# One graph layer with masked attention and a dense adjacency product: another order of evictions and context work in attention, and one weight prepared later

## The chip, the cores and the metric

The program runs on one core of a Trainium2 chip. The metric is the device time of one execution in microseconds; the figure for a kernel is the median of its runs. The kernel before took 2224.44 us (three runs, 2222.01 to 2225.31).

## What is computed

Inputs are x (4096 x 512), an adjacency matrix adj (4096 x 4096) of zeros and ones, key and value (4096 x 512 each), four 512 x 512 weights with their biases for the attention, and a weight with a bias for the second layer.

```python
h = relu(layernorm(x))
q, k, v = h @ Wq.T + bq, key @ Wk.T + bk, value @ Wv.T + bv
scores = (q @ k.T) / 64 * adj
scores = where(abs(scores) < 1e-5, -1e9, scores)
x = x + (softmax(scores) @ v) @ Wm.T + bm
h = relu(layernorm(x))
out = x + adj @ (h @ W1) + b1
```

## The kernel before

The kernel folds Wq with Wk and Wv with Wm, so that keys and values are used almost as they are loaded. Every matmul operand is held as a half-precision upper part and a half-precision lower part (what the upper part misses), and each product is the sum of three matmul passes: upper by upper, upper by lower, lower by upper. Every engine has its own instruction stream, written out by hand, and runs it strictly in that order; semaphores tie the streams together. SyncE issues all transfers, also in a written order.

Stages: the **start** (weights folded, x normalised in eight groups of four row tiles, queries made and stored to memory, keys turned, values multiplied), the **attention** (32 row tiles of 128 rows), the **support** (h @ W1 in eight groups), and the **adjacency product** (32 row tiles).

*Scales in the start.* Each operand's scale is a power of two made from the largest magnitude of the tensor. VectorE scans it (`tensor_reduce` into `mx`), GpSimd joins the 128 partitions (`partition_all_reduce`, L563, L573, L577), VectorE makes the power (`powers_below`). Ordinary operations and the all-reduce on GpSimd need different code: in the instruction order an `ISA` row stands wherever it changes. GpSimd also makes the lower parts of the queries (`lower_queries`, L566, four operations per group), which SyncE stores (`store_queries`, L356); ScalarE makes the next query parts only when the buffers are free of them (`q_lo`). W1 and the folded Wv/Wm (`w2`) are scanned together on VectorE (L1183), split into upper parts on ScalarE (L942) and lower parts on VectorE (L1192), and w1's parts are stored to memory and fetched back ahead of the support.

*A step of attention* (`attention_step`) works on two row tiles: the scores of tile t and the context of tile t - 1. TensorE makes eight score chunks of 512 columns, 12 matmuls each (L752), in four banks: chunk n needs the eviction of chunk n - 4. Then it makes the context in four quarters of 24 matmuls (L741), each of which needs its quarter of the probabilities, turned by a transposing transfer (`p_turned`).

VectorE evicts the chunks into the tile's 128 x 4096 buffer and multiplies with the adjacency (`evict_scores`, L1280). ScalarE takes magnitudes of two chunks at a time (L979), VectorE masks them and takes their maximum (`mask_chunk`, L1246 to L1250). After the last mask comes the shift (L1269 to L1274), then on ScalarE the exponentials with their sums (L986) and the upper parts (L998), on VectorE the lower parts (`lower_probs`, L1254). The upper and lower parts have two buffers for four quarters, so quarter m + 2 waits until quarter m is turned. At the end of the step VectorE adds the finished context to x (`first_x1`, L1290) and inverts the sum of the tile that was just exponentiated (`inverse_of_sum`). Row tile t - 2 is normalised in between (`normalise2`, L1308, which waits for the store of its x1; `lower_h2`, L1312).

SyncE in a step: store of x1, load of the next x tile, the transposition and store of an older tile's second layer input, the four probability transpositions, and the adjacency and query tile of two tiles ahead.

## Time and profile before

| | us |
|---|---|
| median of three runs | 2224.44 |
| the profiled execution | 2223.36 |
| span of its instructions | 2221.6 |
| TensorE busy | 2118.7 (95%) |
| VectorE busy | 1309.9 (59%) |
| ScalarE busy | 722.9 (33%) |
| GpSimd busy | 244.4 (11%) |
| mean granted TensorE clock | 0.986 of full speed |

The span is what the profiler sees from the first to the last instruction; the execution's own time is 1.8 us longer. A busy share is an average over all stages. TensorE is the busiest engine in each of them, so what counts is what it waits for and where. A line such as L752 stands for the instruction in the code above, for scores and evictions in every step alike. In timelines the times are microseconds from the span's start, and the bracket at a row's end is the time for which the engine stood idle before it, with what ended that idleness. PE is TensorE, PEld its weight loads, DVE is VectorE, ACT is ScalarE, POOL is GpSimd, SPq is the queue of SyncE.

### The profile page before, as it was taken

How to read it: one execution, taken by the hardware profiler on the slowest of the kernel's cores; microseconds unless marked ns; L12 is line 12 of the kernel's file. 1: busy time of each engine (PE TensorE's matmuls, PEld its weight loads, DVE VectorE, ACT ScalarE, POOL GpSimd, SP SyncE). 2: the span in 40 equal slices, each digit the busy share in tenths (PEclk: the TensorE clock that was granted, in tenths of full speed). 3: DMA queues.
4: the chain of work that ended last, by engine and by line, in shares of the span. 5: the costliest groups of instructions: out<-in, count | busy, mean ns of one | idle time of the engine just before them, and what ended most of it. 6: DMA issues, size and time to landing. Idle time of an engine off the chain costs nothing.

```text
span 2221.6 us, 25150 instructions
## 1 busy us (share of the span) xinstructions
PE 2118.7 (95%) x9736; PEld 970.7 (44%) x9736; DVE 1309.9 (59%) x1738; ACT 722.9 (33%) x922; POOL 244.4 (11%) x106
## 2 busy tenths in 40 slices
PE   8797899999999999999999999999999999999999
PEld 4444444444444444444444444444444444444444
DVE  4785556656666665666666566656663455555552
ACT  4785343343343334334333433443341200000000
POOL 0241000000000000000000000000000013333331
PEclk9899899999999999999999999999999999999999
DMA  6766447455436445643644464455447599999992
GB/s 217 261 231 176 125 103 175 109 123 156 118 101 144 142 109 123 157 117 101 144 142 109 120 157 116 102 137 151 109 82 259 161 263 267 265 264 264 265 266 64
DMA packets 532300, 360.82 MB, mean 162 GB/s; under 512 B 471840, under 2 KB 471840, under 8 KB 523808
## 3 DMA queue, kind: packets, MB, share of 16 engines
q1 hardware_dynamic: 532256, 360.24, 59.3%
q8 instruction: 27, 0.44, 0.1%
q14 instruction: 17, 0.14, 0.0%
HBM read 208.15 MB, written 34.60 MB: 109 GB/s over the span
## 4 chain that ended last, share of the span: by engine, by line
PE 35%; DMA 23%; DVE 19%; ACT 11%; issue 7%; SPq 5%; POOL 0%; DVEq 0%; ACTq 0%; POOLq 0%
PE ps L826 20%; DMA x_scr<-work_region 11%; DMA work_region<-work_region 10%; DVE work_region L1248 5%; ACT work_region L979 4%; PE ps L803 4%; PE ps L732 4%; ACT work_region L986 3%; DVE work_region L1246 3%; DVE work_region L1280 3%; SPq L442 3%; PE ps L752 2%; DVE rmax L1250 2%; PE ps L741 2%; DVE work_region L1254 2%
## 5 line engine op out<-in xcount | busy, mean ns | idle before, releaser
L752 PE MATMUL ps<-key_region,work_region 128*128 128x512 f16 x3072 | 678.3, 380 | 45.9 <-DVE work_region L1280 45.8
L741 PE MATMUL ps<-value_region,work_region 128*128 128x512 f16 x3072 | 668.3, 379 | 1.9 <-DMA work_region<-work_region 1.9
L752 PEld LDWEIGHTS ps<-key_region,work_region 128*128 128x128 f16 x3072 | 297.8, 98 | 417.4 <-DVE work_region L1280 65.3
L741 PEld LDWEIGHTS ps<-value_region,work_region 128*128 128x128 f16 x3072 | 300.5, 98 | 365.2 <-issue 3.2
L826 PE MATMUL ps<-key_region,value_region 128*128 128x512 f16 x2048 | 442.2, 379 | 0.0
L1254 DVE TENSOR_TENSOR work_region<-work_region 128x1024 f16<-128x1024 f32 x128 | 157.8, 1234 | 280.0 <-ACT work_region L998 280.0
L826 PEld LDWEIGHTS ps<-key_region,value_region 128*128 128x128 bf16 x2048 | 200.4, 98 | 241.6
L979 ACT ACTIVATE work_region<-work_region 128x1024 f32<-128x1024 f32 x128 | 135.2, 1056 | 337.0 <-DVE work_region L1280 336.2
L583 POOL TENSOR_TENSOR work_region<-work_region,b_b 128x512 f32<-128x512 f32 x32 | 66.8, 2088 | 1424.0 <-DMA work_region<-in_x_dram 1424.0
L1280 DVE SCALAR_TENSOR_TENSOR work_region<-ps,r_s,work_region 128x512 f32<-128x512 f32 x256 | 180.5, 744 | 17.3 <-DVE linv L1263 13.7
L986 ACT ACTIVATE work_region<-work_region,nbias,sc 128x1024 f32<-128x1024 f32 x128 | 158.4, 1238 | 90.4 <-DVE nbias L1274 90.4
L591 POOL TENSOR_TENSOR work_region<-work_region 128x512 f32<-128x512 f32 x32 | 134.1, 4192 | 381.8 <-DMA work_region<-x_scr 381.8
L998 ACT CAST work_region<-work_region 128x1024 f16<-128x1024 f32 x128 | 133.6, 1045 | 111.6 <-DMA work_region<-work_region 107.1
L1248 DVE TENSOR_TENSOR work_region<-work_region 128x1024 f32<-128x1024 f32 x128 | 158.8, 1241 | 4.4
L1250 DVE TENSOR_REDUCE rmax<-work_region 128x1 f32<-128x1024 f32 x128 | 156.2, 1220 | 4.4
L1246 DVE TENSOR_SCALAR work_region<-work_region,sc 128x1024 f32<-128x1024 f32 x128 | 103.9, 812 | 84.1 <-ACT work_region L979 84.1
L1383 DVE SCALAR_TENSOR_TENSOR work_region<-ps,sc,work_region 128x512 f32<-128x512 f32 x32 | 24.0, 751 | 214.3 <-PE ps L826 214.3
L1375 DVE SCALAR_TENSOR_TENSOR work_region<-work_region 128x4096 bf16<-128x4096 f32 x32 | 141.6, 4425 | 4.0
L1003 ACT ACTIVATE work_region<-work_region 128x512 f16<-128x512 f32 x32 | 20.1, 630 | 228.7 <-DVE work_region L1308 228.7
L732 PE MATMUL ps<-work_region 128*128 128x512 f16 x384 | 87.3, 386 | 0.5 <-DMA work_region<-value_region 0.5
L1308 DVE TENSOR_SCALAR work_region<-work_region,mv,rs 128x512 f32<-128x512 f32 x32 | 17.5, 546 | 100.2 <-DMA x_scr<-work_region 100.1
L1373 DVE CAST work_region<-work_region 128x4096 bf16<-128x4096 f32 x32 | 73.1, 2284 | 0.0
(126 smaller groups left out, 1113.0 us busy)
## 6 DMA issues: line engine op xcount, KB each, us to landing
work_region<-in_adj_dram SPq DMA_DIRECT2D x64, 2048.0 KB, 8.4
work_region<-in_L_gnn_value_dram SPq DMA_DIRECT2D x12, 1024.0 KB, 7.5
work_region<-in_x_dram SPq DMA_DIRECT2D x8, 1024.0 KB, 6.9
value_region<-in_L_gnn_key_dram SPq DMA_DIRECT2D x8, 1024.0 KB, 9.4
q_scr<-work_region SPq DMA_DIRECT2D x8, 1024.0 KB, 5.1
work_region<-q_scr SPq DMA_DIRECT2D x32, 256.0 KB, 8.1
work_region<-in_x_dram SPq DMA_DIRECT2D x32, 256.0 KB, 2.8
x_scr<-work_region SPq DMA_DIRECT2D x32, 256.0 KB, 8.4
```

Of the source, the lines that this page charges most:

```text
L732: last = pe.matmul(value_bank(v), value_T[TURNED_TO[g]][:, lh, v % GT, a, :], w2hl[:, a, rh, :], start=(n == 0), stop=(n == 3 * DB - 1))
L741: last = pe.matmul(bank(6 + b), pT[m][:, lh * (SC // P) + k, :], VV[:, (SC // P) * m + k, rh, :], start=(m == 0 and k == 0 and i == 0), st ...
L752: last = pe.matmul(bank(n % 4), qT[s[1]][:, lh, a, :], KT[:, rh, a, n * D:(n + 1) * D], start=(i == 0), stop=(i == 3 * DB - 1))
L826: last = pe.matmul(bank(b % 2), aT[:, b, m, :], SUP[:, m, h, :], start=(m == 0 and h == 0), stop=(m == NT - 1 and h == 1))
L979: act.activation(sizes, tt[s[1]][:, n * SC:(n + 1) * SC], ACT.Abs).then_inc(abs_made, 1)
L986: act.activation(chunk, chunk, ACT.Exp, bias=nbias[:, 2:3], scale=col(I_G), accum_out=rsum[:, n:n + 1]).then_inc(exp_made, 1)
L1246: dve.tensor_scalar(sizes, sizes, col(THR), col(BIG), ALU.is_lt, ALU.mult).then_inc(hidden_found, 1)
L1248: dve.tensor_tensor(wide, wide, sizes, ALU.add).then_inc(scores_masked, 1)
L1250: dve.tensor_reduce(rmax[:, m:m + 1], wide, AX_X, ALU.max).then_inc(max_chunk, 1)
L1254: dve.tensor_tensor(phl[:, m % 2, 1, :], T[:, m * SC:(m + 1) * SC], phl[:, m % 2, 0, :], ALU.subtract).then_inc(p_lo, 1)
L1280: dve.scalar_tensor_tensor(chunk, bank(n % 4), r_s[:, bass.ds(t, 1)], chunk, ALU.add, ALU.mult).then_inc(scores_scaled, 1)
L1375: dve.scalar_tensor_tensor(unequal, tt[b], 0.0, a_bf[:, b, :], ALU.add, ALU.not_equal, accum_out=miss[:, bass.ds(t, 1)]).then_inc(adj_comp ...
```

## The change

Attention, from the third row tile on:

- VectorE makes only lower parts 0 and 1 of a tile at the end of its step. Lower parts 2 and 3 and the inverse of the sum move into the next step, behind the evictions of chunks 1 and 2. Mask 0 stands behind the eviction of chunk 4, and masks 1 to 3 behind that of chunk 7, instead of one mask behind chunks 2, 4, 6 and 7.
- ScalarE makes all four exponentials before upper parts 2 and 3.
- TensorE makes the first context quarter between score chunks 5 and 6. For the last tile there are no scores, and the four quarters stand together.
- SyncE transposes quarters 2 and 3 of the tile before at the start of a step, right behind the store of x1, and loads the adjacency and query of the next tile behind them.

W1 is no longer prepared in the start. It is loaded into a free tile buffer in the last step, scanned, joined by a fourth all-reduce on GpSimd (ahead of the last `add_bias`), and split into its place right before the support. The copy in memory goes. In the start, w2 is scanned alone, its scale is made one group later, its upper part stands behind group 7's work on ScalarE, and its lower part at the end of VectorE's start. The all-reduce of key and value maxima moves ahead of the lower query parts of group 5.

TensorE, last rows of the written-out steps before the loop (context of tiles 0 and 1 on L741 before and L740 now; scores of tile 2 on L752 and L756). Before:

```order
L752 MATMUL ps<-key_region,work_region 128x512 x24
L741 MATMUL ps<-value_region,work_region 128x512 x96
L752 MATMUL ps<-key_region,work_region 128x512 x96
L741 MATMUL ps<-value_region,work_region 128x512 x96
L320 UNCONDITIONAL_BRANCH
```

Now:

```order
L756 MATMUL ps<-key_region,work_region 128x512 x24
L740 MATMUL ps<-value_region,work_region 128x512 x96
L756 MATMUL ps<-key_region,work_region 128x512 x72
L740 MATMUL ps<-value_region,work_region 128x512 x24
L756 MATMUL ps<-key_region,work_region 128x512 x24
L740 MATMUL ps<-value_region,work_region 128x512 x72
L320 UNCONDITIONAL_BRANCH
```

The scores of tile 2 are split 72 and 24 (chunks 0 to 5, 6 and 7), with the first quarter of tile 1's context between.

VectorE, beginning of the last step with scores (evictions write 128x512, lower parts 128x1024 from `work_region` alone, the mask is three operations ending in `rmax`, the normalisation goes through `rs`). Before:

```order
L1280 SCALAR_TENSOR_TENSOR work_region<-ps,r_s,work_region 128x512 x3
L1246 TENSOR_SCALAR work_region<-work_region,sc 128x1024
L1248 TENSOR_TENSOR work_region<-work_region 128x1024
L1250 TENSOR_REDUCE rmax<-work_region 128x1
L1303 RECIPROCAL rs<-rs 128x1
L1305 TENSOR_SCALAR rs<-rs 128x1
L1308 TENSOR_SCALAR work_region<-work_region,mv,rs 128x512
L1280 SCALAR_TENSOR_TENSOR work_region<-ps,r_s,work_region 128x512 x2
L1246 TENSOR_SCALAR work_region<-work_region,sc 128x1024
L1248 TENSOR_TENSOR work_region<-work_region 128x1024
L1250 TENSOR_REDUCE rmax<-work_region 128x1
```

Now:

```order
L1290 SCALAR_TENSOR_TENSOR work_region<-ps,r_s,work_region 128x512 x2
L1264 TENSOR_TENSOR work_region<-work_region 128x1024
L1290 SCALAR_TENSOR_TENSOR work_region<-ps,r_s,work_region 128x512
L1264 TENSOR_TENSOR work_region<-work_region 128x1024
L1269 TENSOR_REDUCE linv<-rsum 128x1
L1271 RECIPROCAL linv<-linv 128x1
L1273 TENSOR_SCALAR linv<-linv,sc 128x1
L1290 SCALAR_TENSOR_TENSOR work_region<-ps,r_s,work_region 128x512
L1313 RECIPROCAL rs<-rs 128x1
L1315 TENSOR_SCALAR rs<-rs 128x1
L1318 TENSOR_SCALAR work_region<-work_region,mv,rs 128x512
L1290 SCALAR_TENSOR_TENSOR work_region<-ps,r_s,work_region 128x512
```

The first mask went behind five evictions, and two lower parts and the sum's inverse (`rsum`, `linv`) came in between the first four.

GpSimd in the start (`gmx<-mx` is an all-reduce, `ISA` alone a change of code, `q_hi` the lower query parts). Before:

```order
L569 TENSOR_TENSOR work_region<-work_region 128x4x128 [waits q_hi] x4
L573 ISA
L573 ISA gmx<-mx 128x2 [waits weights_scanned]
L569 ISA
L569 TENSOR_TENSOR work_region<-work_region 128x4x128 [waits q_hi] x24
L577 ISA
L577 ISA gmx<-mx 128x2 [waits maxima_made]
L569 ISA
L569 TENSOR_TENSOR work_region<-work_region 128x4x128 [waits q_hi] x4
```

Now:

```order
L565 TENSOR_TENSOR work_region<-work_region 128x4x128 [waits q_hi] x4
L569 ISA
L569 ISA gmx<-mx 128x1 [waits w2_scanned]
L565 ISA
L565 TENSOR_TENSOR work_region<-work_region 128x4x128 [waits q_hi] x16
L573 ISA
L573 ISA gmx<-mx 128x2 [waits maxima_made]
L565 ISA
L565 TENSOR_TENSOR work_region<-work_region 128x4x128 [waits q_hi] x12
```

The second all-reduce shown stands behind 16 instead of 24 lower query parts, with 12 instead of 4 behind it.

The diff, cut to its core:

```diff
@@ SyncE, start and attention
-                if k == 1:
-                    sp.wait_ge(weight_product, 2 * DB + 2)
-                    sp.dma_start(w1_s, w1.rearrange("(a p) d -> p a d", p=P)).then_inc(w1_in, 16)
...
-            sp.dma_start(w1_scr, w1hl.rearrange("p a h d -> p (a h d)")).then_inc(w1_stored, 16)
...
+            turn_probs(1, 0)
+            turn_probs(1, 1)
             for t in range(2, NT):
                 store_x1(t - 2)
+                turn_probs(t - 1, 2)
+                turn_probs(t - 1, 3)
+                if t + 1 < NT:
+                    attention_loads(t + 1)
+                else:
+                    sp.dma_start(w1_s, w1.rearrange("(a p) d -> p a d", p=P)).then_inc(w1_in, 16)
                 load_x(t - 1)
                 turn_h2(t - 2)
                 turn_probs(t, 0)
                 store_h2(t - 2)
-                for m in range(1, HC):
-                    turn_probs(t, m)
-                if t + 2 < NT:
-                    attention_loads(t + 2)
+                turn_probs(t, 1)
             store_x1(NT - 2)
+            turn_probs(NT - 1, 2)
+            turn_probs(NT - 1, 3)
+            load_h2(0)
+            load_h2(1)
...
-            sp.dma_start(w1p.rearrange("p a h d -> p (a h d)"), w1_scr).then_inc(w1_back, 16)
@@ GpSimd
-            for k in range(1, NG - 1):
+            for k in range(1, NG):
+                if k == NG - 3:
+                    pool.wait_ge(maxima_made, 2)
+                    pool.partition_all_reduce(gmx[:, 2:4], mx[:, 2:4], P, RMAX).then_inc(maxima_shared, 1)
                 lower_queries(k)
...
-            with pool.Fori(1, NT) as t:
+            with pool.Fori(1, NT - 1) as t:
                 add_bias(t)
+            pool.wait_ge(w1_scanned, 1)
+            pool.partition_all_reduce(gmx[:, 5:6], mx[:, 5:6], P, RMAX).then_inc(maxima_shared, 1)
+            add_bias(NT - 1)
@@ TensorE
+                            elif n == 5:
+                                context_free(c)
+                                context_products(idx(c), c[1], 0)
...
-                    for m in range(HC):
+                    for m in range(1, HC):
                         context_products(t, c[1], m)
...
-            pe.wait_ge(w1_back, 16)
+            pe.wait_ge(w1_hi, 1)
+            pe.wait_ge(w1_lo, 1)
@@ ScalarE
-                if k == 3:
-                    act.wait_ge(weight_scales, 1)
-                    for w, g, staged in ((w232, G_W2, w2hl), (w1_s, G_W1, w1hl)):
-                        act.activation(staged[:, :, 0, :], w, ACT.Copy, scale=col(g)).then_inc(weight_hi, 1)
+                if k == NG - 1:
+                    act.wait_ge(w2_scaled, 1)
+                    act.activation(w2hl[:, :, 0, :], w232, ACT.Copy, scale=col(G_W2)).then_inc(weight_hi, 1)
...
                         for n in range(HC):
                             exponentials(n)
-                            upper_parts(idx(s), tt[s[1]], n)
+                            if n < 2:
+                                upper_parts(idx(s), tt[s[1]], n)
+                        upper_parts(idx(s), tt[s[1]], 2)
+                        upper_parts(idx(s), tt[s[1]], 3)
...
+                        act.activation(w1p[:, :, 0, :], w1_s, ACT.Copy, scale=col(G_W1)).then_inc(w1_hi, 1)
@@ VectorE, attention
+                            if n == 1:
+                                lower_probs(t - 1, tt[c[1]], 2)
                             if n == 2:
+                                lower_probs(t - 1, tt[c[1]], 3)
+                                inverse_of_sum(t - 1)
+                            if n == 3:
                                 normalise2(t - 2)
                             if n == 4:
+                                mask_chunk(t, T, 0)
                                 lower_h2(t - 2)
...
-                    mask_chunk(t, T, HC - 1)
+                    for m in range(HC - 1 if first or second else 1, HC):
+                        mask_chunk(t, T, m)
                     shift(t)
                     if c:
-                        for m in range(HC):
+                        for m in range(2):
                             lower_probs(t, T, m)
                 else:
+                    lower_probs(NT - 1, tt[1], 2)
+                    lower_probs(NT - 1, tt[1], 3)
+                    inverse_of_sum(NT - 1)
+                    dve.wait_ge(w1_in, 16)
+                    dve.tensor_reduce(mx[:, 5:6], w1_s, AX_XY, ALU.max, apply_absolute_value=True).then_inc(w1_scanned, 1)
                     normalise2(NT - 2)
                     lower_h2(NT - 2)
+                    dve.wait_ge(maxima_shared, 4)
+                    powers_below(wch, 5, 6, G_W1)
...
+                    dve.scalar_tensor_tensor(w1p[:, :, 1, :], w1_s, col(G_W1), w1p[:, :, 0, :], ALU.mult, ALU.subtract).then_inc(w1_lo, 1)
...
-                if s and c:
-                    inverse_of_sum(idx(s))
```

## Rows read from the trace of the kernel before

**Rows 1.** Waits of TensorE: us in total, times, longest us
```profile
PE ps L752 <- DVE work_region L1280: 45.8, 31, 2.5
...
PE ps L803 <- DMA work_region<-h_scr: 4.6, 1, 4.6
...
PE ps L741 <- DMA work_region<-work_region: 1.9, 1, 1.9
```

**Rows 2.** Stretches: length, busy us of each engine, PEclk, DMA share, GB/s
```profile
340.00:1000.00 660.00, 635.79 (x2933) 285.18 (x2932) 419.80 (x597) 254.14 (x302) 33.93 (x16) 1.00 0.52 132
```

**Rows 3.** TensorE's timeline, last chunk of a step: start, us, operation, idle before
```profile
472.24 2.76 PE L752 MATMUL ps<-key_region,work_region 128*128 128x512 f16 x12 [1.60 <-DVE work_region L1280]
```

**Rows 4.** VectorE's timeline, normalisation and evictions of chunks 3 and 4 in a step
```profile
1595.89 0.55 DVE L1308 TENSOR_SCALAR work_region<-work_region,mv,rs 128x512 f32<-128x512 f32 x1 [3.65 <-DMA x_scr<-work_region]
1596.35 1.40 DVE L1280 SCALAR_TENSOR_TENSOR work_region<-ps,r_s,work_region 128x512 f32<-128x512 f32 x2
```

**Rows 5.** VectorE's timeline, from the end of a context on
```profile
1627.02 0.75 DVE L1290 SCALAR_TENSOR_TENSOR work_region<-ps,linv,work_region 128x512 f32<-128x512 f32 x1
...
1628.74 0.15 DVE L1298 TENSOR_SCALAR mv<-mv 128x1 f32<-128x1 f32 x1
```

**Rows 6.** Groups by line: busy us, mean ns of one, idle before, releaser
```profile
L1280 DVE SCALAR_TENSOR_TENSOR work_region<-ps,r_s,work_region 128x512 f32<-128x512 f32 x256 | 180.5, 744 | 17.3 <-DVE linv L1263 13.7 <-PE ps L752 3.6
...
L1254 DVE TENSOR_TENSOR work_region<-work_region 128x1024 f16<-128x1024 f32 x128 | 157.8, 1234 | 280.0 <-ACT work_region L998 280.0
...
L986 ACT ACTIVATE work_region<-work_region,nbias,sc 128x1024 f32<-128x1024 f32 x128 | 158.4, 1238 | 90.4 <-DVE nbias L1274 90.4
...
L998 ACT CAST work_region<-work_region 128x1024 f16<-128x1024 f32 x128 | 133.6, 1045 | 111.6 <-DMA work_region<-work_region 107.1
```

**Rows 7.** VectorE, ScalarE, SyncE: last mask, first exponential, transposing transfer, waiting copy
```profile
1609.28 0.81 DVE L1246 TENSOR_SCALAR work_region<-work_region,sc 128x1024 f32<-128x1024 f32 x1 [1.20 <-ACT work_region L979]
...
1611.38 1.22 DVE L1250 TENSOR_REDUCE rmax<-work_region 128x1 f32<-128x1024 f32 x1
...
1613.27 1.24 ACT L986 ACTIVATE work_region<-work_region,nbias,sc 128x1024 f32<-128x1024 f32 x1 [2.72 <-DVE nbias L1274]
...
1617.10 1.91 SPq L442 DMA_TRANSPOSE work_region<-work_region  x1
...
1621.39 1.04 ACT L998 CAST work_region<-work_region 128x1024 f16<-128x1024 f32 x1 [2.06 <-DMA work_region<-work_region]
```

**Rows 8.** GpSimd's timeline, around two all-reduces of the start
```profile
81.60 0.37 POOL L573 PARTITION_ALL_REDUCE gmx<-mx  x1 [6.04 <-issue]
...
92.68 2.26 POOL L569 TENSOR_TENSOR work_region<-work_region 128x512 f16<-128x512 f32 x2 [10.71 <-issue]
...
182.20 2.26 POOL L569 TENSOR_TENSOR work_region<-work_region 128x512 f16<-128x512 f32 x2 [6.69 <-issue]
```

**Rows 9.** VectorE, ScalarE and TensorE in the start: weights and two waits
```profile
71.42 4.47 DVE L1183 TENSOR_REDUCE mx<-key_region 128x1 f32<-128x2048 f32 x2
...
111.46 3.29 DVE L1192 SCALAR_TENSOR_TENSOR key_region<-key_region,sc 128x2048 f16<-128x2048 f32 x1
...
96.60 2.00 ACT L942 ACTIVATE work_region<-key_region,sc 128x2048 f16<-128x2048 f32 x1
...
108.08 3.65 PE L683 MATMUL ps<-ident,work_region 128*128 128x128 f32 x16 [7.95 <-ACT work_region L875]
...
184.29 1.12 PE L698 MATMUL ps<-ident,value_region 128*128 128x128 f32 x4 [5.87 <-ACT work_region L914]
```

**Rows 10.** SyncE and TensorE: load of the first query tiles, first scores
```profile
176.46 0.81 SPq L374 DMA_DIRECT2D work_region<-q_scr  x2
...
190.78 3.34 PE L752 MATMUL ps<-key_region,work_region 128*128 128x512 f16 x12
```

**Rows 11.** TensorE's timeline, last contexts and support product
```profile
1642.88 41.60 PE L741 MATMUL ps<-value_region,work_region 128*128 128x512 f16 x192
...
1689.06 23.21 PE L803 MATMUL ps<-work_region 128*128 128x512 f16 x96 [4.58 <-DMA work_region<-h_scr]
```

83 lines of the change are left out of this document (40 added, 43 removed).

## The prediction

> **What bounds the kernel now.** I read the table of engine waits first, for TensorE alone. Its longest single line is a wait of score matmuls (L752) for VectorE's evictions (L1280): 45.8 us in 31 waits, none longer than 2.5 us [rows 1]. Two more lines of that table matter for this change: 1.9 us before the first context matmuls, and 4.6 us before the support product, which waited for the reloaded activations [rows 1]. The table by stretches shows TensorE's granted clock at 1.00 through the first half of attention, with TensorE busy 635.79 of 660 us [rows 2]. So the clock gives nothing back here: that is 2.4 GHz already, and what can be won is the waits.
>
> TensorE's timeline of a step shows where the 45.8 us sit: seven of the eight score chunks run, the eighth waits 1.60 us for an eviction [rows 3], and nearly every step has one such wait, before chunk 7. VectorE's timeline says why. It evicts three chunks, masks two of them, starts the normalisation of an older row tile, and there stands still 3.65 us until the store of x1 has landed; the eviction of chunk 3 is queued behind that, from 1596.35 on [rows 4], and chunk 7 needs chunk 3's bank. The store is late because SyncE issues it behind a 2 MB load of the adjacency.
>
> **A. The new order in attention.** TensorE's work is the same: 192 context matmuls take 41.60 us [rows 11], so a chunk of 12 is 2.60, a quarter of the context (24) is 5.20, and a step with 96 of each kind is 41.6. I set a step of the new order at 0. Chunks 0 to 5 end at 15.6, the first context quarter of the row tile before at 20.8, chunks 6 and 7 at 23.4 and 26.0, the other quarters at 41.6.
>
> From the context's end VectorE spends 1.9 us on the finished tile's x1 and its statistics (1627.02 to 1628.89) [rows 5], perhaps 2 us more where its last lower part runs over the step's end. An eviction is 0.74 us, a lower part 1.23 [rows 6]. So chunk 0, ready at 2.6, is evicted by about 4.5, and chunk 1 (ready 5.2) by 6. Then come, each behind its chunk, one lower part, chunk 2 (by 8.6), another lower part, the sum's inverse, and chunk 3 (ready 10.4, by 11.5). TensorE needs the banks of chunks 0 to 3 at 10.4, 13.0, 20.8 and 23.4. The slacks are 6, 7, 12 and 12 us, against waits of 1 to 2 us now. The normalisation comes behind eviction 3, and the x1 store is now the first thing in SyncE's step, ahead of the adjacency. So the 45.8 us go whole in my forecast.
>
> What is late next is the first context quarter. By the old order it starts 41.6 us after its own tile's last chunk has ended, by the new one 41.6 + 15.6 - 26.0 = 31.2 us after. Masks 1 to 3 all stand behind the eviction of chunk 7 (26.0 + 0.74). One mask takes from 1609.28 to 1612.60, 3.3 us, and waited up to 1.20 for ScalarE's magnitudes [rows 7]. The first waits for nothing, the two behind it from 0 to 1.20 each, so they end between 36.7 and 39.1. From the mask's end to the first exponential passes 0.67 us [rows 7]. Then come the exponential 1.24 (and about 0.2 for reading its sum), the half-precision copy 1.04, the lower part 1.23 [rows 6], and the transposing transfer, 4.3 us from its issue at 1617.10 until the copy that needs it starts at 1621.39 [rows 7]. Sum: 45.4 to 47.8; I take 46, as the magnitudes are ready early except where one buffer holds them up. TensorE asks at 41.6 + 15.6 = 57.2, so 11 us are spare in every step.
>
> Bounds of this term: all 45.8 us at best. At worst I leave 15 us (0.5 a step), about a third, since no row shows VectorE in this order. The 1.9 us before the first context stay: row tile 0's quarters keep their place.
>
> **B. The end of attention.** The last context has no scores in front of it, so TensorE asks for its first quarter at 41.6 and gets it at 46: a new wait of 4.4 (3.8 to 6.2). That context ends at 46 + 20.8 = 66.8. Now it ends at 41.6 + 20.8 = 62.4 of the same step, and the support product starts 4.58 later, at 67.0 [rows 11]. The two loads that it waited for are issued earlier by the new order, with no load of w1's halves in front, so this wait is covered.
>
> In its place stands the work on w1. After the last lower part (about 50.6) follow the sum's inverse (under 1), w1's scan (half of 4.47), the all-reduce 0.37, the normalisation of tile 30 and some seven small operations (about 3.5), ScalarE's upper half 2.00 and VectorE's lower half, at worst 3.29 [rows 8, 9]. That ends near 62.5, 4 us before TensorE asks. So B is -0.2, from -4 (no new wait) to +5 (w1 late, or the loads).
>
> **C. The start.** Removed near the first half: w1's scan (2.2), both halves of w1 (2.00 on ScalarE, 3.29 on VectorE [rows 9]), one load and one store of 1 MB; w2's halves move to the end of the start. TensorE waited 7.95 us at 108.08 for a normalisation that stood behind ScalarE's two weight halves [rows 9]; about 4 of these go, and the next groups gain some 2 more. The wait of 5.87 us before the last key transposes [rows 9] goes too, since the all-reduce over keys and values and its reload now stand earlier.
>
> Against that: this all-reduce now stands ahead of group 5's lower query parts. GpSimd sat 10.71 us in "issue" behind one all-reduce and 6.69 us behind the other before its next ordinary operation [rows 8]. The maxima need the last key scan, so the lower parts of group 5 come some 4 to 8 us later than now. SyncE's order hangs on them: store of group 5, value and 2 MB of adjacency, store of group 6, then the load of the first query tile, now at 176.46, which TensorE needs for its first scores, now at 190.78 [rows 10]. So the gain at one end is partly eaten at the other. Bounds: -8 (the 6 us at the groups and 2 more at the end) to +4 (a reload of 10.71 where I count 6.69). I take -3, nearer to the gains, because their waits have rows and the reload's lateness is partly covered by other work.
>
> The Trainium skill (GPSIMD Engine Reference, Instruction dispatch) says that the first call of a freshly loaded kernel on GpSimd pays about 6 us for loading its code, unseen in the profile. By that rule the added fourth all-reduce would put 6 us into B, and with the reload behind it the last bias addition would be late as well. This trace agrees on the size, 6.04 us before one all-reduce [rows 8].
>
> In this kernel the load has a cover: GpSimd has nothing to do between tile 30's bias, in the first half of the last step, and w1's maxima (about 54). If the load started only then, w1 would be ready at 68.5 and B would be +1.5. The reload behind it delays the bias of tile 31 by 6.69 to 10.71, to 62 to 66, which the last x1 (66.8) barely feels; and TensorE asks for that x1 only after the first support group, 10 us later.
>
> **Sum.** The profiled execution took 2223.36 us around a span of 2221.6; the median of the three runs is 2224.44, 1.1 above it. 2223.36 - 45.8 (A) - 0.2 (B) - 3 (C) = 2174.4. I predict 2174.
>
> **Rivals.**
> 1. *VectorE's order keeps a part of the waits.* Lower parts 2 and 3 now stand between evictions, and each waits for a transfer that frees its buffer. ScalarE's copies waited 107.1 us for such transfers in 128 operations [rows 6], so the wait exists; but it would have to exceed 12 us to reach TensorE. If it costs 0.5 to 1 us a step: 2189 to 2204.
> 2. *The start loses.* A reload of 10.71 us plus the chain of stores and loads on SyncE: +4 to +10 instead of -3, so 2181 to 2187, and more where the first query tile is late as well.
> 3. *The change doesn't do what it says*: evictions 0 and 1 come late because the older tile's x1 is still in front of them, and chunk 4 waits in place of chunk 7. Against it, the context's end and chunk 0's end are 2.6 us apart, and the small work between takes 2. Time: 2174 plus most of 45.8, about 2215 to 2225.
> 4. *Slower than before: the first context quarter becomes the bound.* It sits between chunks 5 and 6 and needs 46 us of serial work; from 57.2 on, each us later costs 30 us in all (30 steps). At 12.8 us of lateness against 46 the gain of 49 is used up; at 14, 60 - 57.2 = 2.8 us a step make it 2258. For it speaks only that all three masks now stand behind chunk 7. Against it, the longest part that could grow, the transfer, would have to take 15 us rather than 4.3.
>
> **Chances.** Forecast (2165 to 2185) 0.80; rival 1, 0.07; rival 2 beyond 2185, 0.06; rival 3, 0.03; rival 4, 0.04. The range of eight in ten: best ends of all three terms give 2223.4 - 45.8 - 4 - 8 = 2165.6; the worst ends of B and C give 2186.6, and some of rival 1 takes it to 2190. So 2165 to 2190. About 0.2% (4.4 us) is what can be told from no change: faster 0.94 (forecast, rivals 1 and 2, a part of rival 3), same 0.02, slower 0.04.
>
> **What would show it.** A: TensorE's wait of scores for L1280's successor near 0, steps of 41.6 us, no wait before context quarter 0 inside the loop. B: one wait of 3.8 to 6.2 us before the last context, none above 1 us before the support product. C: first scores near 187 us instead of 190.78; GpSimd idle in "issue" before group 5's lower query parts. Wrong it would be if score chunks still wait for evictions, or context quarters for transfers in every step.

## The result and where the 61 us sit

The kernel before takes 2223.23 us (median of 4 runs, 2220.27 to 2225.31), the kernel after 2161.97 us (4 runs, 2160.45 to 2163.11): a ratio of 0.9725, with a 95% interval from 0.9708 to 0.9742. The forecast was 2174, with 2165 to 2190 as the range. The direction and the place were right, the gain was 12 us larger than forecast, and the time lies 3 us below the range.

The two profiled executions took 2223.36 and 2162.07 us, around spans of 2221.6 and 2160.3. I cut both spans at the same five events: the first scores, the scores of row tile 2, the scores of row tile 31, the support product and the convolution. These are the stretches of before; the columns are the stretch, its length, TensorE's busy time with its matmuls, its granted clock (1.00 is 2.4 GHz), the DMA share and GB/s.

```profile
0.00:190.78 190.78, 159.02 (x689) 0.91 0.66 235
190.78:366.96 176.18, 160.68 (x761) 0.96 0.55 130
366.96:1622.16 1255.20, 1209.32 (x5569) 1.00 0.50 127
1622.16:1689.06 66.90, 62.32 (x290) 0.98 0.57 147
1689.06:1774.27 85.21, 85.21 (x385) 0.97 0.63 201
1774.27:2221.60 447.33, 442.19 (x2049) 1.00 0.85 238
```

The same six stretches of after:

```profile
0.00:182.78 182.78, 156.84 (x689) 0.96 0.65 225
182.78:362.29 179.51, 162.61 (x762) 0.95 0.56 136
362.29:1564.05 1201.76, 1201.76 (x5570) 1.00 0.51 132
1564.05:1630.16 66.11, 62.31 (x289) 1.00 0.66 151
1630.16:1713.04 82.88, 82.88 (x385) 1.00 0.66 216
1713.04:2160.30 447.26, 442.19 (x2049) 1.00 0.85 238
```

Length against length, after gains 8.00 at the start, gives 3.33 back in the two stepping-in row tiles, gains 53.44 in the loop (29 steps), 0.79 around the last context, 2.33 in the support product and 0.07 in the convolution: 61.30 in all. In the forecast's terms, A (the loop) was 45.8 and is 53.4, B (the end) was 0.2 and is 3.1, C (the start) was 3 and is 4.7. The largest error is in A: there the idle time of before, 1255.20 - 1209.32 = 45.88, went as forecast, and 7.56 us of busy time went with it, with the same 5,569 or 5,570 matmuls.

The three longest lines of what TensorE still waits for in after, in the table of waits (total, times, longest, in us):

```profile
PE ps L697 <- DVE key_region L1232: 17.1, 5, 5.5
PE ps L682 <- ACT work_region L884: 9.4, 5, 4.2
PE ps L740 <- DMA work_region<-work_region: 5.7, 2, 3.8
```

The line of scores that waited for evictions [rows 1] is gone. The first two lines belong to the start and the first row tile. In the third, 1.9 us before the first context stay as they were, and 3.8 are the new wait before the last one. TensorE's timeline of one step and of the end (start, duration, operation, idle before):

```profile
486.61 15.70 PE L756 MATMUL ps<-key_region,work_region 128*128 128x512 f16 x72
502.15 5.34 PE L740 MATMUL ps<-value_region,work_region 128*128 128x512 f16 x24
507.33 5.34 PE L756 MATMUL ps<-key_region,work_region 128*128 128x512 f16 x24
...
1609.45 20.88 PE L740 MATMUL ps<-value_region,work_region 128*128 128x512 f16 x96 [3.80 <-DMA work_region<-work_region]
1630.16 20.88 PE L811 MATMUL ps<-work_region 128*128 128x512 f16 x96
```

Two things are to be seen. No row of the step has an idle time. And each row's duration reaches about 0.16 us past the start of the next (486.61 + 15.70 = 502.31, and the next starts at 502.15): the end of a run of matmuls is shown later than TensorE is free for others. The Trainium skill (Perfetto Trace Analysis, Per-engine timelines) says that the profiler computes a matmul's end instead of observing it. By that rule the 0.16 us is a modelled tail; the rows agree that it overlaps the next run.

VectorE's timeline of that step shows the new order, with the evictions of chunks 0 to 3, a lower part behind the second and the third, and the normalisation behind the fourth:

```profile
490.91 0.75 DVE L1290 SCALAR_TENSOR_TENSOR work_region<-ps,r_s,work_region 128x512 f32<-128x512 f32 x1 [0.64 <-issue]
491.99 0.75 DVE L1290 SCALAR_TENSOR_TENSOR work_region<-ps,r_s,work_region 128x512 f32<-128x512 f32 x1 [0.33 <-PE ps L756]
492.66 1.22 DVE L1264 TENSOR_TENSOR work_region<-work_region 128x1024 f16<-128x1024 f32 x1
494.58 0.75 DVE L1290 SCALAR_TENSOR_TENSOR work_region<-ps,r_s,work_region 128x512 f32<-128x512 f32 x1 [0.70 <-PE ps L756]
...
497.17 0.75 DVE L1290 SCALAR_TENSOR_TENSOR work_region<-ps,r_s,work_region 128x512 f32<-128x512 f32 x1 [0.17 <-PE ps L756]
...
498.31 0.55 DVE L1318 TENSOR_SCALAR work_region<-work_region,mv,rs 128x512 f32<-128x512 f32 x1
```

Counted from the step's start at 486.61, the evictions end at 5.1, 6.1, 8.7 and 11.3 us (forecast: 4.5, 6, 8.6, 11.5), and the normalisation has no wait for the store any more, where it stood still 3.65 us in [rows 4]. So the order works as it was worked out. What was wrong is the price of the waits that it removes.

### The profile page after: what moved, and what is told of

Read it like the earlier page. It is cut to its first block, busy times and chain, and to the rows that moved or that the text cites. A ratio compares the mean times of both kernels' runs of the same rounds, so it can differ in the third digit from the quotient of the medians.

```text
span 2160.3 us, 25158 instructions
## 1 busy us (share of the span) xinstructions
PE 2108.6 (98%) x9736; PEld 972.5 (45%) x9736; DVE 1309.7 (61%) x1744; ACT 718.5 (33%) x922; POOL 220.5 (10%) x107
## 4 chain that ended last, share of the span: by engine, by line
PE 91%; DMA 3%; ACT 2%; issue 2%; DVE 2%; POOL 0%; SPq 0%; ACTq 0%; POOLq 0%
PE ps L740 30%; PE ps L756 30%; PE ps L835 20%; PE ps L811 4%; PE ps L731 4%; DMA work_region<-in_L_gnn_value_dram 2%; PE ps L617 1%; PE ps L624 1%; PE ps L697 1%; PE ps L670 0%; DMA q_scr<-work_region 0%; ACT work_region L923 0%; DMA work_region<-work_region 0%; POOL work_region L565 0%; DVE work_region L1237 0%
## 5 line engine op out<-in xcount | busy, mean ns | idle before, releaser
L740 PE MATMUL ps<-value_region,work_region 128*128 128x512 f16 x3072 | 673.2, 379 | 5.7 <-DMA work_region<-work_region 5.7
L756 PE MATMUL ps<-key_region,work_region 128*128 128x512 f16 x3072 | 676.0, 380 | 0.0
L740 PEld LDWEIGHTS ps<-value_region,work_region 128*128 128x128 f16 x3072 | 300.2, 98 | 368.9 <-issue 6.6
L756 PEld LDWEIGHTS ps<-key_region,work_region 128*128 128x128 f16 x3072 | 300.4, 98 | 362.0 <-issue 0.8
L1290 DVE SCALAR_TENSOR_TENSOR work_region<-ps,r_s,work_region 128x512 f32<-128x512 f32 x256 | 192.0, 750 | 294.6 <-PE ps L756 283.5
L579 POOL TENSOR_TENSOR work_region<-work_region,b_b 128x512 f32<-128x512 f32 x32 | 40.5, 1265 | 1379.1 <-DMA work_region<-in_x_dram 1367.2
L1258 DVE TENSOR_TENSOR work_region<-work_region 128x1024 f32<-128x1024 f32 x128 | 156.8, 1225 | 4.4
L811 PE MATMUL ps<-work_region,value_region 128*128 128x512 f16 x288 | 62.3, 379 | 0.0
L731 PEld LDWEIGHTS ps<-work_region 128*128 128x128 f16 x384 | 38.5, 100 | 47.6 <-issue 4.5
```

What stands on the lines that cost most here:

```text
L731: last = pe.matmul(value_bank(v), value_T[TURNED_TO[g]][:, lh, v % GT, a, :], w2hl[:, a, rh, :], start=(n == 0), stop=(n == 3 * DB - 1))
L740: last = pe.matmul(bank(6 + b), pT[m][:, lh * (SC // P) + k, :], VV[:, (SC // P) * m + k, rh, :], start=(m == 0 and k == 0 and i == 0), st ...
L756: last = pe.matmul(bank(n % 4), qT[s[1]][:, lh, a, :], KT[:, rh, a, n * D:(n + 1) * D], start=(i == 0), stop=(i == 3 * DB - 1))
L811: last = pe.matmul(bank(GT * (g % 2) + s), h2g[g][:, s, lh, a, :], w1p[:, a, rh, :], start=(n == 0), stop=(n == 3 * DB - 1))
L1258: dve.tensor_tensor(wide, wide, sizes, ALU.add).then_inc(scores_masked, 1)
L1290: dve.scalar_tensor_tensor(chunk, bank(n % 4), r_s[:, bass.ds(t, 1)], chunk, ALU.add, ALU.mult).then_inc(scores_scaled, 1)
```

## Experiments

### Which half of the change carries the loop

**The new loop in the old start.** The kernel before with everything that the change does between the second row tile and the end of attention; w1 is prepared at the start, as before. On TensorE and VectorE:

```
+                            elif n == 5:
+                                context_free(c)
+                                context_products(idx(c), c[1], 0)
...
+                            if n == 1:
+                                lower_probs(t - 1, tt[c[1]], 2)
+                            if n == 2:
+                                lower_probs(t - 1, tt[c[1]], 3)
+                                inverse_of_sum(t - 1)
+                            if n == 3:
+                                normalise2(t - 2)
```

> The new order inside the attention loop on VectorE, ScalarE, SyncE and TensorE, with the start of the kernel and the treatment of w1 as before. Question: how much of the 61.3 us of profiled gain lies in the loop. Theory 1 (each wait of TensorE costs its idle time and about 0.24 us of matmul time beside it): from the first scores of row tile 2 to the first scores of row tile 31 the trace of before has 1255.20 us, with 45.9 us idle, and the trace of after 1201.76 without idle time; so this kernel has 1201.8 there too, and 53.4 us are gained: 2223.2 - 53.4 = 2169.8, give or take the end of attention (3.8 us of new wait before the last context, the reload of w1's halves still there): 2168 to 2174. Theory 2 (the forecast's sum: only the idle time goes, and the other 7.6 us of that stretch come from the changes at the start and elsewhere): about 1209 us in the stretch, 2176 to 2180. First scores near 190.8 us by both, as in before.

Measured: 2173.34 us (4 runs), ratio 0.9774 (0.9758 to 0.9790). The loop's stretch and the support product's:

```profile
370.88:1572.64 1201.76, 1201.76 (x5569) 1.00 0.51 132
...
1641.51:1724.39 82.88, 82.88 (x384) 1.00 0.65 207
```

The stretch is 1201.76 us, the same as in after to the hundredth. So the loop's 53.4 us come from the loop's own order and nothing else, and theory 1 has both the stretch and the time; the idea that the 7.6 us came from other parts of the change falls. The rest of the change (start and w1) is worth 2173.3 - 2162.0 = 11 us.

**The change without the early quarter, and the early quarter alone.** Two kernels divide the change. The first is after (with its new start and end) with all four context quarters behind chunk 7. VectorE, ScalarE and SyncE all keep their new orders there:

```
-                            elif n == 5:
-                                context_free(c)
-                                context_products(idx(c), c[1], 0)
...
-                    if not s or (isinstance(t, int) and t == 0):
-                        context_free(c)
-                        context_products(t, c[1], 0)
+                    context_free(c)
+                    context_products(t, c[1], 0)
```

> The kernel after, but TensorE takes all four context quarters behind score chunk 7 again, as before; VectorE keeps the new order. Question: which half of the change does it. By the forecast's slacks VectorE alone is enough: evictions 0 to 3 done at 4.5, 6, 8.6 and 11.5 us of a step against 10.4, 13.0, 15.6 and 18.2 at which TensorE would ask without the early quarter, so no wait: about 2162, the same as after. Rival (the early quarter is what makes room): some wait before chunk 6 or 7 in each step, 0.3 us or more, 2170 or later. The last context's wait of 3.8 us stays by both.

The second is before with the lines of the early quarter added on TensorE and nothing else.

> The kernel before, with one edit: TensorE takes the first context quarter of the row tile before between score chunks 5 and 6. VectorE, ScalarE and SyncE keep the old order. By slacks: eviction 3 is late by 1 to 2.5 us at chunk 7 in before; with the quarter in front chunk 7 is asked for 5.2 us later, so these waits all go as well. Theory 1 then gives the stretch of 1201.8 us and 2223.2 - 53.4 = 2170 (2168 to 2174, with the wait of 4.6 us before the support product kept); theory 2 (idle time alone) 2177. Rival (the wait for the store of x1 moves on with the step, as VectorE's next step starts later too): a part of the 45.8 us stays, 2185 to 2215.

Measured: without the early quarter 2157.74 us (ratio 0.9710, 0.9694 to 0.9726), lower than after; the early quarter alone 2225.95 us (10 runs, ratio 1.0014, 1.0004 to 1.0024), no gain at all, and beyond both ranges of its expectation. The loop and the end of attention without the early quarter:

```profile
360.03:1561.79 1201.76, 1201.76 (x5570) 1.00 0.52 133
1561.79:1623.95 62.16, 62.16 (x290) 1.00 0.64 147
```

The loop has no idle time without the early quarter, and the end has none either: 62.16 us where after has 66.11. The early quarter removes nothing in this kernel, and it brings the 3.8 us wait before the last context. The expectation had that wait stay by both theories, which was wrong: the early quarter stands ahead of a tile's last two chunks, and without it the first transposition of the last tile's probabilities is issued at 35.8 us of the step instead of 41.0, earlier by more than the 3.8 us. With the quarter alone, TensorE's timeline and VectorE's own waits in the loop (369.46 to 1618.25 us) show why nothing is won:

```profile
941.16 5.35 PE L757 MATMUL ps<-key_region,work_region 128*128 128x512 f16 x24 [1.65 <-DVE work_region L1289]
```

```profile
DVE work_region L1263 <- ACT work_region L1007: 261.4, 116, 4.4
DVE work_region L1317 <- DMA x_scr<-work_region: 84.9, 29, 3.9
DVE work_region L1255 <- ACT work_region L988: 81.1, 114, 1.2
...
DVE work_region L1289 <- PE ps L757: 4.8, 12, 0.6
```

The row's 24 matmuls are chunks 4 and 5: the wait has moved from chunk 7 to chunk 4, that is from eviction 3 to eviction 0. VectorE spends over 420 us of the loop waiting for ScalarE and for the store, and only 4.8 us waiting for TensorE. An engine that hardly ever waits for TensorE is not fed by it. The loop is 1248.79 us long there, 43.1 a step. The kernel before shows the same in its loop (366.96 to 1622.16 us): VectorE is busy 793 us and waits 343 us for ScalarE and 89 for the store, together 1225 of 1255 us, and for TensorE it waits here:

```profile
DVE work_region L1280 <- PE ps L752: 1.0, 2, 0.6
```

So with the old orders VectorE's round (evictions, masks, the lower parts with their waits for ScalarE and, through it, for transfers, x1, the store's wait) sets the length of the step, with either order of TensorE. The forecast, and my expectation here, saw only the last link of that round. The same table for after, in its loop (362.29 to 1564.05 us):

```profile
DVE work_region L1290 <- PE ps L756: 272.2, 174, 5.1
DVE work_region L1264 <- ACT work_region L1006: 105.4, 58, 2.6
```

Now VectorE spends most of its idle time waiting for TensorE. Lower parts wait 58 times instead of 116, and the lines of the masks and of the store are gone. These runs keep the new orders of VectorE, ScalarE and SyncE together; which of the three is needed was not tried apart.

**Only the last link.** Before, with the normalisation that waits for the store moved behind eviction 3:

```
-                            if n == 2:
+                            if n == 3:
                                 normalise2(t - 2)
```

> The kernel before with one line moved: VectorE's normalisation of the older row tile, which waits for the store of x1, comes behind eviction 3 instead of ahead of it. It tests the reason that the forecast gave for the waits (eviction 3 is queued behind that normalisation, and chunk 7 needs chunk 3's bank). If that reason is the whole one: the waits at chunk 7 go, the step is 41.5 us, and the time is 2170 to 2176. Rival (after the run with the early quarter alone, whose step stayed at 43.3 us while the wait moved from chunk 7 to chunk 4): VectorE's whole chain from eviction 7 over the masks, the lower parts with their waits for transfers and x1 to eviction 0 of the next row tile is what is late, and the normalisation is only its last place; then eviction 0 becomes late at chunk 4 and the waits stay, at 1 us or more a step: 2195 to 2225.

Measured: 2219.2 us (10 runs, 2213.86 to 2223.67), ratio 0.9976 (0.9962 to 0.9990): about 5 us of the 53. Its trace is of the fastest of the ten runs; the loop there is 1242.38 us, and the wait stands at chunk 4 again (48 matmuls, chunks 4 to 7):

```profile
934.07 10.53 PE L752 MATMUL ps<-key_region,work_region 128*128 128x512 f16 x48 [1.35 <-DVE work_region L1280]
```

So the queue behind the store's wait, which the forecast gave as the reason [rows 4], was a true wait but not the bound. With the whole new order of the loop, in which lower parts 2 and 3 also leave their place ahead of eviction 0, the waits are gone.

### What a wait costs beside its idle time

**Short and longer waits put back into after.** A loop of 1201.76 us without idle time is a good yardstick: a wait that is added shows its whole price. Three kernels have waits of three lengths.

```
                         for n in range(CH):
+                            if n == 7:
+                                pe.wait_ge(scores_scaled, CH * idx(s) + n)
                             score_chunk(s, n, True)
```

> The kernel after with one added wait a step: score chunk 7 also waits until chunk 6 has been evicted (row tiles 1 to 31). It puts a known number of short waits, 30 or 31, back into a loop that has none. Chunk 6 ends, its eviction takes 0.75 us and some 0.15 us pass on either side of it, so 0.8 to 1.1 us of idle time each, 25 to 34 in all. Question: what a wait costs beside its idle time. Theory 1 (a fixed price of about 0.24 us in each wait): TensorE's busy time over the loop rises by 6 to 8 us with the same matmuls. Theory 2 (a wait costs its idle time alone): busy time the same to within 1 us. Theory 3 (a price in proportion to the idle time, 7.6 to 45.9 in before, or 0.165): 4 to 5.6 us.

```
+                            if n == 5:
+                                pe.wait_ge(scores_masked, HC * idx(s) + 1)
```

> The kernel after with a longer added wait: score chunk 5 also waits until VectorE has added the mask to the first quarter of the same row tile (which stands behind the eviction of chunk 4), row tiles 1 to 31. In the trace without the early quarter chunk 4 ended at 911.75 us and the mask's addition at 914.62, so about 3 us of idle time a step, 85 to 95 in all. The first dose had 26.6 us idle in the loop and 4.96 us of added busy time, 0.165 us a wait or 0.186 of the idle time; before had 45.9 idle in 31 waits and 7.56 us, 0.244 a wait or 0.165 of it. Theory 1 (a fixed price a wait, 0.16 to 0.25 us): 5 to 7.5 us of added busy time. Theory 3 (in proportion to the idle time): 14 to 17 us.

```
-                            elif n == 5:
+                            elif n == 0:
                                 context_free(c)
                                 context_products(idx(c), c[1], 0)
```

> The kernel after with the first context quarter behind score chunk 0 instead of chunk 5. It tests the sum for when that quarter is ready, and so how far the change stood from being slower. TensorE asks for it at 41.6 + 2.6 = 44.2 us of its own row tile's step. The forecast had it ready at 46 (45.4 to 47.8); the 3.80 us wait before the last context in the trace of after puts it at 41.6 + 3.8 = 45.4. At 45.4: 1.2 us of idle time a step and 0.17 beside it, 30 steps, 41 us: 2203. At 46: 1.8 a step, 2221. At 47.8: 3.6 a step and more for the clock, 2275 or later. If the quarter is ready much earlier inside the loop than at the end: no wait, 2162.

Measured: 2193.86 us (2 runs), 2288.49 and 2254.06 us (one execution each). The loop's stretch, for the three in this order:

```profile
356.65:1589.99 1233.34, 1206.72 (x5570) 1.00 0.50 129
```

```profile
362.66:1686.04 1323.38, 1239.34 (x5569) 0.97 0.46 120
```

```profile
364.95:1651.03 1286.08, 1226.81 (x5570) 0.98 0.48 123
```

TensorE's only line of waits in those stretches, in the same order:

```profile
PE ps L756 <- DVE work_region L1292: 26.6, 29, 0.9
```

```profile
PE ps L756 <- DVE work_region L1260: 84.0, 29, 2.9
```

```profile
PE ps L740 <- DMA work_region<-work_region: 59.3, 28, 2.5
```

The busy time above 1201.76, per listed wait, beside the mean idle time of one:

| kernel | idle us in the loop, waits | mean idle, us | added busy us | per wait, us |
|---|---|---|---|---|
| after with a wait at chunk 7 | 26.6, 29 | 0.92 | 4.96 | 0.17 |
| before | 45.9, 31 | 1.48 | 7.56 | 0.24 |
| quarter after chunk 0 | 59.3, 28 | 2.12 | 25.05 | 0.89 |
| after with a wait at chunk 5 | 84.0, 29 | 2.90 | 37.58 | 1.30 |

The short wait costs 0.17 us more than its idle time, and the tail is 0.16 us. I read the one as the other: with a wait behind it, the tail no longer overlaps the next run, so it counts as busy time and is lost. That was a fixed price as in theory 1, though under its range, and the middle of theory 3's range. The longer waits refute both, the fixed price (5 to 7.5 us) and the proportion (14 to 17), with 37.58. What they do to the clock is in TensorE's timeline of the kernel with the wait at chunk 5, and in the granted clock of 4.64 us right behind that wait:

```profile
602.84 2.76 PE L756 MATMUL ps<-key_region,work_region 128*128 128x512 f16 x12 [2.90 <-DVE work_region L1260]
...
647.36 4.02 PE L756 MATMUL ps<-key_region,work_region 128*128 128x512 f16 x12 [2.90 <-DVE work_region L1260]
```

```profile
647.36:652.00 4.64, 4.64 (x14) 0.64 0.96 391
```

The same 2.90 us of idle time is followed once by 12 matmuls in 2.76 us, once by 12 in 4.02 us with the clock at 0.64 of 2.4 GHz, so at 1.2 GHz for much of that time. In this kernel's loop 21 of the 29 waits are followed by 12 matmuls in 4.02 to 4.45 us, the other eight by 12 in 2.76. With the quarter after chunk 0, 12 of the 28 waits are followed by 24 matmuls in 6.99 to 7.04 us instead of 5.35; with the wait at chunk 7, all 29 by 12 in 2.76. Every fall of the granted clock in these loops begins within 1.4 us of the end of such a wait. So the last column of the table is a mean of two kinds of wait: some 0.17 us for each, and about 1.6 us more for each behind which the clock fell. In before one wait is of the second kind, with 12 matmuls in 4.27 us instead of 2.76:

```profile
1597.15 4.27 PE L752 MATMUL ps<-key_region,work_region 128*128 128x512 f16 x12 [2.09 <-DVE work_region L1280]
```

So before's 7.56 us are 31 tails (5.0 to 5.3), 1.7 at a lower clock (1.5 in this row and 0.2 in the next), and some 0.6 in gaps too short to be listed: four runs of 84 score matmuls take 18.34 to 18.55 us where the others take 18.29.

The third kernel also tests when the first quarter is ready. Its 59.3 us over 29 steps are 2.04 us each and put it at 44.2 + 2.0 = 46.2 us of the step; the forecast had 46. The lateness cost more than the expectation had, though: it gave 2221 for a quarter ready at 46, with idle time and 0.17 us a wait, where one execution took 2254.06. The loop's 25.05 us of added busy time, some 20 of them behind those 12 waits, are the larger part of the difference.

### The start and the end

**The all-reduce over the key and value maxima, back in its old place.** The kernel after with:

```
-                if k == NG - 3:
+                if k == NG - 1:
                     pool.wait_ge(maxima_made, 2)
```

> The kernel after with the all-reduce over the key and value maxima back ahead of group 7's lower query parts, where it was in before; all else as after. It divides the gain at the start (first scores at 180 to 183 us with the new start in three traces, 190.8 to 192.3 with the old one in three). The forecast's reckoning (moving w1's work away gives 6 us at the groups, the all-reduce's place gives some 2 and its reload of 6.7 us ahead of group 5 costs as much or more): first scores near 183, within 2 us of after's, time within 3 us of after. Rival (the place of the all-reduce is what counts, since the last key transposes waited 5.9 us behind its reload): first scores at 187 to 190, time 4 to 7 us above after.

Measured: 2164.20 us (4 runs), ratio 0.9732 (0.9712 to 0.9752). TensorE's old wait before the last key transposes is back, and GpSimd's reload stands ahead of group 7 again:

```profile
179.97 1.12 PE L697 MATMUL ps<-ident,value_region 128*128 128x128 f32 x4 [6.38 <-ACT work_region L923]
186.46 3.75 PE L756 MATMUL ps<-key_region,work_region 128*128 128x512 f16 x12
...
177.88 2.26 POOL L565 TENSOR_TENSOR work_region<-work_region 128x512 f16<-128x512 f32 x2 [8.29 <-issue]
```

The first scores start at 186.46 us, between the new start (179.96 to 183.47 in the traces that have it) and the old one (190.78 to 192.33 in four). But the scores of row tile 2 start at 363.28, within the 356.65 to 365.03 of the traces with the new place. So the place moves the first scores by 3 to 6.5 us (3.7 against the trace of after), where the expectation had less than 2 and the rival 4 to 7: on the first scores neither was right. Nearly all of it is given back in the first two row tiles, and the time is within 3 us of after, as expected. The old start reaches row tile 2 at 366.96, 370.88, 369.46 and 367.44 us in the traces of before, of the new loop alone, of the quarter alone and of the moved normalisation, 368.7 on average; the seven traces with the whole new start average 361.9. So C is worth about 6.8 us, of which the two traces that made the pair show 4.7. That most of it comes from w1's work leaving the start follows from the single trace at 363.28, against executions that differ by 8 us, and so is likely rather than shown.

In the trace of after, the reload ahead of group 5's lower parts, on which rival 2 rested, is there:

```profile
148.05 0.37 POOL L573 PARTITION_ALL_REDUCE gmx<-mx  x1 [9.62 <-DVE mx L1204]
155.38 2.26 POOL L565 TENSOR_TENSOR work_region<-work_region 128x512 f16<-128x512 f32 x2 [6.96 <-issue]
```

**The clock behind the wait before the support product.** No kernel was made for this; the comparison lies in five traces. In before that product's first 96 matmuls took 23.21 us behind a wait of 4.58 [rows 11]; in after they take 20.88, with no wait. The whole product takes 85.21 us behind 4.6 us of waiting in before, 85.32 behind 7.0 us (the quarter alone), 84.62 behind 6.5 us (the moved normalisation), and 82.88 behind 2.6 us (the new loop alone) or none (after). Right behind before's wait the granted clock is low:

```profile
1690.00:1695.00 5.00, 5.00 (x16) 0.62 1.05 403
1695.00:1700.00 5.00, 5.00 (x25) 1.00 1.05 394
```

16 matmuls in 5 us instead of 25 is 1.9 us, most of the 2.33. So that wait cost 4.6 + 2.3, and the forecast priced it at 4.6.

### A faster version

Three kernels on one chip: after, after without the early quarter, and the latter with the first row tile's masks deferred, which had been run once before. VectorE's part of the deferral (ScalarE's magnitudes move to match):

```
-                        if first or second:
-                            if n % 2 == 0 and n:
+                        if first and n >= 5:
+                            mask_chunk(t, T, n - 5)
+                        if first or second:
+                            if second and n % 2 == 0 and n:
                                 mask_chunk(t, T, n // 2 - 1)
```

> The kernel after with TensorE's early context quarter taken back (as in the run of VectorE's order alone, 2157.7 us) and the first row tile's masks deferred: VectorE adds masks 0 to 2 behind chunks 5 to 7 of the first step instead of behind chunks 2, 4 and 6, with ScalarE's magnitudes moved to match. In the trace of after TensorE waits 5.49 us twice and 2.4 us once in that step before key transposes, because a lower value half (2.35 us) and a mask (3.3 us) stand ahead of the lower key parts on VectorE. If the masks are the movable part, each of the two waits falls by about 3.2 us and the slower matmuls behind it (6.57 and 6.82 us where others take 5.34) become shorter too: 6 to 9 us less, 2149 to 2152. Rival (the value transfers and splits of that step are next in line): less than 3 us, 2155 to 2158.

> The kernel after, run beside the next two on one chip, as their yardstick: 2160 to 2164 us by its earlier runs; first scores at 180 to 183 us, 1201.8 us from the scores of row tile 2 to those of row tile 31, and one wait of 3.8 us before the last context.

> VectorE's new order without TensorE's early context quarter, beside the kernel after. Its earlier trace had no wait before the last context, 62.16 us from the scores of row tile 31 to the support product where after has 66.11. If that wait is the price of the early quarter and the loop needs none of it, this kernel is 3.9 us faster than after: 2156 to 2160. Rival (the earlier 2157.7 came from that run's start): within 1.5 us of after.

> The same with the first row tile's masks deferred. Its earlier trace had the two waits of 5.49 us down to 2.25 and a new wait of 3.2 us for a value load. Expected 2 to 5 us below the kernel without the deferral: 2152 to 2156.

Measured together, 5 runs each: after 2165.12 us (ratio 0.9735, 0.9717 to 0.9753), without the early quarter 2156.61 (0.9701, 0.9688 to 0.9715), with the deferred masks 2155.70 (0.9701, 0.9688 to 0.9715); the first run of the deferred masks gave 2153.06 (0.9678, 0.9654 to 0.9701). So leaving the early quarter out beats after by some 4 to 8.5 us (4.2 between the medians of the first, separate measurements, 8.5 here; all five runs lie below all five of after). The two traces are 7.1 us apart: 3.96 is the stretch before the support product (62.16 against 66.12), and 3.1 lies ahead of row tile 2, where executions of one kernel differ as much. Deferring the masks makes the two waits of 5.49 us into waits of 2.25, as expected, but lets a value load become late (3.29 us in the repeated trace). The expected gains, 6 to 9 us and then 2 to 5, did not come: no difference can be told between the two kernels in the common measurement.

## Why the prediction was right and where it was wrong

**A, the mechanism.** Right in what the change does: the waits of scores for evictions go entirely, the evictions end within 0.6 us of their forecast times, the first quarter is ready at 46.2 us of the step (in the kernel that asks for it early) against a forecast of 46, and no wait stands ahead of it in the loop of after. The steps are 41.44 us, forecast 41.6. None of the four rivals came about.

**A, the size: the step that failed.** The forecast took "all 45.8 us at best", with the sentence that the clock gives nothing back there. That bound treats the idle column as the whole price of a wait. The loop gave 53.4. The 7.6 us beside the idle time are, as worked out above, some 5 us in tails of 0.16 us that otherwise lie under the next run of matmuls, 1.7 of lower clock behind one wait, and 0.6 in gaps too short to be listed. The error could have been seen: the stretch of before holds 635.79 us of busy time for 2933 matmuls in 660 us [rows 2], or 216.8 ns each, while 192 in 41.60 us [rows 11], less one tail, are 215.8 ns. With 53.4 in place of 45.8 the same sum gives 2166.8, inside the range; B and C, both inside their bounds, came out better than forecast by 4.6 us together and took the time below it.

**A, the reason for the old waits.** Partly wrong, without effect on the sum. The forecast named the normalisation's wait for the store; moving that alone brought 5 us, and the early quarter, whose 5.2 us of room should have cured it, brought nothing. The bound was VectorE's whole round. That the waits went all the same is luck as far as the forecast's reason goes: the change also moved the other links. The new orders of VectorE, ScalarE and SyncE do the work, and the early quarter only adds the wait at the end.

**B.** Forecast -0.2, measured -3.1. The new wait before the last context is 3.80 us (forecast 4.4, from 3.8 to 6.2), the one before the support product is gone, and w1's lower half ends at 1625.51, 61.5 us into the step that starts at 1564.05 (forecast 62.5), before TensorE asks at 66.1. What was missed is the slower clock behind the old wait: 2.33 us. That the new wait of 3.80 cost no clock was not foreseen either, and it is not so in every kernel: the same wait was followed by 96 matmuls in 20.88 us in after, but in 22.16 to 22.57 us in the three kernels with waits put back into the loop. The fourth all-reduce's code load was covered. It ran at 1617.99, 0.14 us after the scan of w1 had ended at 1617.85:

```profile
1615.56 2.29 DVE L1374 TENSOR_REDUCE mx<-work_region 128x1 f32<-128x2048 f32 x1
...
1617.99 0.38 POOL L584 PARTITION_ALL_REDUCE gmx<-mx  x1 [32.18 <-DVE mx L1374]
1630.26 1.26 POOL L579 TENSOR_TENSOR work_region<-work_region,b_b 128x512 f32<-128x512 f32 x1 [11.89 <-issue]
```

The Trainium skill's rule of about 6 us for a first call (GPSIMD Engine Reference, Instruction dispatch) would have put 1.5 us into B if the load had begun only after the scan; this trace shows that it had not. Behind it, though, 11.89 us passed before the last bias addition, above the 6.69 to 10.71 that I took; the last x1 then waited 6.1 us for it on VectorE, and TensorE did not wait for it: its support product has no idle time.

**C.** Forecast -3 (from -8 to +4); 4.7 in the pair of traces, about 6.8 over all traces. The wait of 7.95 us [rows 9] became 4.18, as forecast (about 4 go). The first scores came at 182.78 instead of the forecast 187, so the all-reduce's reload ahead of group 5 cost less than I feared. Of these 8 us 2.2 are TensorE's busy time for the same 689 matmuls (159.02 to 156.84, at a clock of 0.96 instead of 0.91), which the forecast did not count. Then 3.3 of the 8 us were given back, part of it in a longer wait before key transposes (2.39 us at 194.57, where the like one in before was 0.85). The sign and the chain were right, the size was on the cautious side.

## What to carry to other kernels

A wait's idle time need not be the whole of what its removal brings. Where the waits of the loop here went and nothing else was late, it was the lower bound: to compare, take the time of the same matmuls in a stretch without waits and subtract, and do not call the idle column the best case. Before blaming the operation at which an engine stands still, read that engine's own waits over the whole loop: if it hardly ever waits for the engine that it delays, its round is the likely bound; here moving its last wait brought 5 of 53 us, and giving the other engine more slack brought nothing. When a change has two halves, run each alone; here the orders of the three other engines were the loop's whole gain, and TensorE's early quarter a small loss.

## What the runs showed of the hardware

TensorE's clock reacted to waits that are short beside the work around them, and only sometimes. In steps of 42 to 46 us with one wait each, the matmuls right behind it ran slower after 21 of 29 waits of 2.9 us, after 12 of 28 of about 2.1 us, after one of before's 31 (2.09 us), and after none of 29 of 0.92 us. Equal waits did not have equal effects: behind 2.90 us of idle time the next 12 matmuls took 2.76 us in one step and 4.02 in the next. The wait before the last context was followed by 96 matmuls in 20.88 us in after (3.80 us idle), and by 22.16 us in the kernel with the wait at chunk 7:

```profile
1636.41 22.16 PE L740 MATMUL ps<-value_region,work_region 128*128 128x512 f16 x96 [3.81 <-DMA work_region<-work_region]
```

What decides between them was not tried here. The counts of 21 and 12 come from one execution each.

On GpSimd, the time in "issue" between an all-reduce and the next ordinary operation varied from 6.7 to 12.0 us in the traces of before, after and the moved all-reduce (6.69, 6.96, 8.29, 9.76, 10.29, 10.71, 11.89 and 12.01), so a single row is a poor price for it.
